# Layer 0's scan: delta is summed by TensorE and copied by ScalarE, and GpSimd makes four of sixteen products with C

## What was changed

TensorE adds the four terms in PSUM by multiplying each with the identity (`delta_sum`, eight float32 matmuls of 512 columns, two after each of the groups 4 to 7). ScalarE brings the two halves to memory (`take_delta`, after groups 6 and 8). GpSimd no longer adds terms within the scan; it makes the products with C of groups 6 and 9 beside 2 and 13, and `delta_u` goes from after group 10 to after 11. The argument of softplus for a step is computed earlier, from group 14 (TensorE) and 15 (ScalarE) of two steps before, and the other ScalarE and TensorE pieces change groups.

```diff
-        POOLED = (2, 13)
+        POOLED = (2, 6, 9, 13)
...
+                def delta_sum(h, first, t):
+                    pe.wait_ge(cb_up, t + 1)
+                    pe.wait_ge(tm_up, t + 1)
+                    pe.wait_ge(rl_up, t + 1)
+                    for tile in (TE, TU) if first else (TL, TX):
+                        ins = nc.tensor.matmul(PS[:, F_BANK + h, :], w("ident"), tile[:, h * CH:(h + 1) * CH],
+                                               start=tile is TE, stop=tile is TX)
+                    if not first:
+                        ins.then_inc(sum_mm, 1)
...
-                    if m in (0, 3):
+                    if any(4 * m <= n < 4 * m + 4 for n in POOLED):
                         pe.wait_ge(hp_up, by_pool(s, 4 * m + 3))
...
-                        if n == 0 and not last:
+                        if n == 0 and first:
                             pe.wait_ge(lo_up, s + 2)
-                            if first:
-                                pe.wait_ge(c3_up, (b + 1) * NGR + 2)
                             delta_arg(kn, loaded_u(b, cn, kn))
...
-                        if n == 2 and not last:
+                        if n == 0 and not last:
                             pe.wait_ge(xb_up, s + 2)
                             rows_b(kn, U[kn % 2])
+                        if n == 2 and not last:
+                            pe.wait_ge(bb_up, s + 2)
+                            rows_c(kn, U[kn % 2])
...
-                        if n == 5 and not last:
-                            pe.wait_ge(bb_up, s + 2)
-                            rows_c(kn, U[kn % 2])
-                        if n == 8 and not last:
-                            pe.wait_ge(cb_up, s + 2)
+                        if 4 <= n < 8 and not last:
+                            delta_sum(n // 6, n % 2 == 0, s + 1)
+                        if n == 9 and not last:
                             middle(s + 1)
                         if n == 10 and not last:
                             low_part(s + 1)
+                        if n == 14 and c * NDIR + k < STEPS - 2:
+                            pe.wait_ge(lo_up, s + 3)
+                            ca, ka = after(cn, kn)
+                            delta_arg(ka, loaded_u(b, ca, ka))
...
+                def take_delta(h, step):
+                    act.wait_ge(sum_mm, (b * (STEPS - 1) + step) * 2 + h + 1)
+                    ins = nc.scalar.copy(DL[:, h * CH:(h + 1) * CH], PS[:, F_BANK + h, :])
+                    if h:
+                        ins.then_inc(dl_up, 1)
...
+                        if n == 0:
+                            if first:
+                                argument(kn, s + 1)
+                                absolute(s + 1)
+                            exponential(s + 1)
                         if n == 1:
-                            argument(kn, s + 1)
-                            absolute(s + 1)
+                            take_b(kn, s + 1)
+                            one_plus(s + 1)
                         if n == 2:
-                            exponential(s + 1)
+                            logarithm(s + 1)
+                            one_minus(s + 1)
                         if n == 3:
-                            one_plus(s + 1)
-                            logarithm(s + 1)
-                        if n == 4:
-                            one_minus(s + 1)
-                            take_b(kn, s + 1)
-                        if n == 5:
+                            take_c(kn, s + 1)
                             positive(s + 1)
                         if n == 6:
-                            take_c(kn, s + 1)
-                        if n == 7:
+                            take_delta(0, c * NDIR + k)
+                        if n == 8:
+                            take_delta(1, c * NDIR + k)
                             act.wait_ge(s_in[k % 2], (b * (STEPS // 2) + c * 2 + k // 2 + 1) * 192)
                             high_part(s + 1)
-                        if n == 9:
+                        if n == 10:
                             middle(s + 1)
                         if n == 11:
                             low_part(s + 1)
+                        if n == 15 and c * NDIR + k < STEPS - 2:
+                            argument((kn + 1) % NDIR, s + 2)
+                            absolute(s + 2)
...
-                        if n == 8 and not last:
-                            small(s + 1)
-                        if n == 9 and not last:
-                            big(s + 1)
-                            delta(s + 1)
-                        if n == 10 and not last:
+                        if n == 9:
+                            times_c(k, 6, s)
+                        if n == 11 and not last:
                             delta_u(U[kn % 2], s + 1)
+                        if n == 12:
+                            times_c(k, 9, s)
```

More of the change, by code:

```diff
@@ L181, in layer0 @@
             sem(n) for n in ("arg_mm", "xb_up", "ab_up", "rl_up", "e_up", "u_up", "ln_up", "tm_up"))
+        sum_mm = sem("sum_mm")
         small_up, big_up, dl_up, du_up = sem("small_up"), sem("big_up"), sem("dl_up"), sem("du_up")
@@ L639, in one_plus @@
                     act.wait_ge(e_up, t + 1)
+                    act.wait_ge(du_up, t)
                     nc.scalar.activation(TU, TE, ACT.Identity, bias=w("one")).then_inc(u_up, 1)
@@ L643, in logarithm @@
                     act.wait_ge(u_up, t + 1)
+                    act.wait_ge(du_out, (t + 1) * 16)
                     nc.scalar.activation(TL, TU, ACT.Ln).then_inc(ln_up, 1)
@@ L840, in delta @@
                 def delta(t):
-                    pool.wait_ge(small_up, t + 1)
-                    pool.wait_ge(big_up, t + 1)
+                    pool.wait_ge(small_up, b + 1)
+                    pool.wait_ge(big_up, b + 1)
                     pool.wait_ge(lo_up, t + 1)
```

## What the kernel has to compute

```python
delta = jax.nn.softplus(dts)
A = -jnp.exp(A_logs).reshape(KDIR, D_INNER, D_STATE)

def step(h, inp):
    d, u, b, c = inp
    dA = jnp.exp(d[..., None] * A)
    h = dA * h + (d * u)[..., None] * b[:, :, None, :]
    y = jnp.sum(h * c[:, :, None, :], axis=-1)
    return (h, y)
...
_, ys = lax.scan(step, h0, seq)
```

## Baseline

| what | us |
|---|---|
| time, median of 3 | 7107.54 |
| the profiled execution's own time | 7115.53 |
| its span | 7113.7 |
| VectorE busy (share) | 5314.9 (75%) |
| TensorE matmul busy | 5115.4 (72%) |
| GpSimd busy | 4017.6 (56%) |
| ScalarE busy | 3566.0 (50%) |
| of 400 us inside one image's scan, busy: VectorE / GpSimd / TensorE / ScalarE | 379.01 / 358.15 / 245.25 / 242.76 |

### Its profile

One profiled execution on the slowest core, in us unless ns is written; L12 is line 12 of the kernel. 1 busy time (PEld: TensorE's weight loads), 2 busy tenths in 40 slices (PEclk: granted clock), 3 DMA queues, 4 the chain that ended last, 5 costly groups with the idle time before them and its releaser, 6 DMA issues. The chain is left out here.

```text
span 7113.7 us, 68385 instructions
## 1 busy us (share of the span) xinstructions
PE 5115.4 (72%) x17862; PEld 2144.7 (30%) x17862; DVE 5314.9 (75%) x4767; ACT 3566.0 (50%) x6085; POOL 4017.6 (56%) x2121
## 2 busy tenths in 40 slices
PE   6666657666667666667666666787789899999789
PEld 2111112111112111112111112444444433444468
DVE  7999987999987999987999985555556522789421
ACT  5566656666656566656566654445521165322430
POOL 3888963888963888863988862020035500567200
PEclk8777878777878777878777778888899999999865
DMA  4777754777754777754777751000000000000024
GB/s 135 182 180 180 179 140 121 183 179 178 179 140 120 183 178 178 179 142 117 184 180 177 179 130 65 1 1 7 0 7 0 7 3 0 1 0 0 15 74 151
DMA packets 222539, 756.73 MB, mean 106 GB/s; under 512 B 32880, under 2 KB 33008, under 8 KB 219120
## 3 DMA queue, kind: packets, MB, share of 16 engines
q1 hardware_dynamic: 222192, 752.96, 41.8%
HBM read 633.29 MB, written 67.11 MB: 98 GB/s over the span
## 5 line engine op out<-in xcount | busy, mean ns | idle before, releaser
L853 POOL TENSOR_TENSOR l_R<-l_R 128x1024 f32<-128x1024 f32 x1024 | 2389.5, 2354 | 403.1 <-ACT l_AB L610 195.1
L966 DVE TENSOR_TENSOR_SCAN l_PS<-l_PS,l_HL,l_R 128x1024 f32<-128x1024 f32 x896 | 2108.1, 2353 | 231.1 <-ACT l_PS L676 98.6
L368 PE MATMUL l_PS<-l_S,l_SEL 96*128 96x512 bf16 x2048 | 787.6, 475 | 1419.2 <-ACT l_HL L689 1256.6
L676 ACT ACTIVATE l_PS<-l_PS,l_A 128x512 f32<-128x512 f32 x2048 | 1268.5, 658 | 901.9 <-PE l_PS L368 901.8
L972 DVE TENSOR_TENSOR l_R<-l_PS,l_R 128x1024 f32<-128x1024 f32 x896 | 1097.6, 1225 | 31.0
L368 PEld LDWEIGHTS l_PS<-l_S,l_SEL 96*128 96x128 bf16 x2048 | 139.3, 104 | 2228.1 <-ACT l_HL L689 1935.5
L398 PE MATMUL l_PS<-l_R,l_W 128*32 128x512 f32 x4096 | 615.5, 728 | 20.0 <-DVE l_R L972 20.0
L339 PE MATMUL l_PS<-l_R,l_W 128*128 128x512 f32 x1024 | 591.8, 708 | 47.7 <-ACT l_HI L660 47.7
L1659 POOL TENSOR_TENSOR l2f_H<-l2f_PR 128x512 f32<-128x512 f32 x128 | 161.8, 1264 | 713.3 <-DVE l2f_PR L1742 707.8
L1972 POOL TENSOR_TENSOR l3a_H<-l3a_SQ 128x512 f32<-128x512 f32 x128 | 271.6, 2122 | 461.3 <-DVE l3a_SQ L2072 461.3
L689 ACT COPY l_HL<-l_PS 128x1 f32<-128x1 f32 x896 | 144.4, 161 | 501.9 <-DVE l_R L972 500.9
(11 more groups left out here) (342 smaller groups left out, 8868.8 us busy)
## 6 DMA issues: line engine op xcount, KB each, us to landing
l_R<-l_du SPq DMA_DIRECT2D x1024, 512.0 KB, 6.4
l_du<-l_R SPq DMA_DIRECT2D x64, 512.0 KB, 2.8
l_R<-l_u SPq DMA_DIRECT2D x56, 512.0 KB, 9.8
l_R<-xT SPq DMA_DIRECT2D x8, 2048.0 KB, 8.5
l_S<-l_HI SPq DMA_DIRECT2D x256, 64.0 KB, 2.3
l_S<-l_MID SPq DMA_DIRECT2D x256, 64.0 KB, 5.4
l_S<-l_LO SPq DMA_DIRECT2D x256, 64.0 KB, 6.0
l_u<-l_R SPq DMA_DIRECT2D x32, 512.0 KB, 8.9
```

The costliest lines, as they stand in the source:

```text
L368: nc.tensor.matmul(PS[:, 2 * (n % 2) + h, :], SEL[0:96, r * P:(r + 1) * P], S[:, k % 2, q, h * CH:(h + 1) * CH], start=True, stop=True).th ...
L676: ins = nc.scalar.activation(bank, bank, ACT.Exp, scale=A[:, k * NG + g:k * NG + g + 1])
L853: nc.gpsimd.tensor_tensor(DBU[n % BRING], DUB[n % DRING], BB[k % 2], ALU.mult).then_inc(dbu_up, 1)
L966: nc.vector.tensor_tensor_scan(to[:, ::turn], h[:, ::turn], DBU[n % BRING][:, ::turn], HL[:, k * NG + g:k * NG + g + 1], ALU.mult, ALU.add ...
```

## Measured

The kernel now needs 5.8% more time.

The kernel with the change takes 7514.42 us (median of 4 runs, 7511.48 to 7520.27), the kernel before 7106.78 us beside it: a ratio of 1.0576, with a 95% interval of 1.0557 to 1.0594. That is 408 us slower, or 6.4 us for each of the 64 steps. It lies outside the predicted range, on the forecast side.

A forecast was written before the change was run, and what follows sets the result against it. The prediction took VectorE to set the scan's pace and summed -2.45 + 2 + 1.5 + 1 to +2 us a step, some +120 us. It forecast 7215 us, range 7010 to 7320.

The forecast's parts named there:

- the forecast side: Whole kernel: slower by over 0.2%, chance 0.71; faster by over 0.2% had 0.24, within 0.2% had 0.05.
- What bounds the scan: VectorE sets the pace: 54.8 us of scans and products in a 57.1 us step, about 3 us idle.
- GpSimd stays out of it: GpSimd trades three additions of 2.35 us for two products in the scan and stays below VectorE.
- The mechanism: The price is in the loop refilling two PSUM slots, where TensorE and ScalarE work in order between groups.
- the sum of the waits: VectorE's step: -2.45 for two products, +2, +1.5 and +1 for delays, giving +2 us a step, some +120 us.
- The places after groups 9 and 10: TensorE's middle part and add_y, then a wait before the low part: 2 to 3 us VectorE idle, 0.9 before.
- The low part's late landing: The low part is ready later against the scans, delaying the next step's first scan: 1.5 us a step added.
- ScalarE's bunched pieces: ScalarE's pieces, bunched after groups 15 to 3 with three after group 2, add about 1 us a step.
- The way to the other side: TensorE's eight added matmuls keep its clock up, waits stay 3 us a step: about 6955 us; faster had 0.24.

## Afterwards

### Why the prediction had the side right and the size wrong

The prediction was slower, 7215 us (7010 to 7320); measured were 7514.42 us, against 7106.78 us before. In what follows scan n is VectorE's scan of group n, and a refill is the pair of matmuls by which TensorE writes the next group's delta into one of two PSUM slots, for ScalarE to exponentiate. The middle part, the low part, an add_y and the sum of the four terms are TensorE's other work between refills. The steps of the prediction:

- **What bounds the scan: right for the kernel before.** VectorE set the pace, with 54.8 us of work and about 2.5 us of waits in a step of 57 us. Two products of 1.225 us left it, and its busy time fell by 136 us. With the change its waits are 11.4 us a step.
- **GpSimd stays out of it: right.** With the products of groups 6 and 9 put back on VectorE the kernel took 7499.27 us, 15 us less than with the change, and the step was as long.
- **The mechanism: right.** The prediction put the price in the refill of the two slots: TensorE and ScalarE work in program order, so what stands between two refills delays a scan. The main cause of the slowdown is this order on TensorE, above all at two places: the sum's matmuls with an add_y behind them after group 4, and the middle part with an add_y behind it after group 9. Moving one add_y from after group 9 to after group 8, with no other change, brought 158 of the 408 us back (7356.36 us); part of that came from the clock, as the middle part then ran in its fast form. Cutting the sum to one of its four terms brought 124 us (7390.19 us), and both together 258 us (7256.74 us).
- **The step that failed: the sum of the waits.** It was -2.45 + 2 + 1.5 + 1 = +2 us a step, and measured were +6.4. It left out the pile after group 4 altogether. Two matmuls of the sum (3.62 us at TensorE's lower level, 1.88 at the upper) and an add_y of about 2 us stand there ahead of the refill of group 7, whose scan comes early because GpSimd takes group 6's product. The waits of scans 6 and 7 rose from 0.6 to 3.0 us a step, about 150 us in all, for which the prediction had nothing. With the sum cut to one term they fell to 0.8 us.
- **The places after groups 9 and 10 were too small.** The term was +2 us; forecast were 2 to 3 us of idle there, and measured were 5.1 (3.2 ahead of scan 12, 2.0 ahead of scan 13), against 0.5 before. The middle part was priced at 2.5 us, its form at the upper level, although the prediction itself speaks of its slow form. It takes 4.2 us on average with the change, and the kernel before already ran it at the lower level after a stretch in which TensorE mostly waited:

```profile
1731.47 1.03 PE L368 MATMUL l_PS<-l_S,l_SEL 96*128 96x512 bf16 x2 [2.96 <-ACT l_HL L689]
1732.29 3.62 PE L339 MATMUL l_PS<-l_R,l_W 128*128 128x512 f32 x4
1735.71 1.06 PE L339 MATMUL l_PS<-l_HI,l_SEL 128*128 128x512 bf16 x2
```

- **The low part's late landing, 1.5 us a step: wrong.** It cost nothing. The waits ahead of it had delayed VectorE so much that the DMA was in time: scan 0 waited 0.3 us a step before and not at all after. The 1.36 us that the prediction read there was the longest such wait among the 11 steps, not a typical one. The delays on one path don't add up with those that they hide. It showed only once other waits were gone: with TensorE's low part moved behind group 13's refill, scan 13's wait of 1.6 us vanished, scans 14 to 2 waited 1.3 us more, and the time stayed (7195.82 against 7201.08 us).
- **ScalarE's bunched pieces, 1 us a step: about right in size.** Spreading them brought 56 us, 0.9 us a step, on a kernel with the two piles already reduced. The waits of scans 3 to 5 rose by 1.5 us with the change, of which this explains the part at scan 5.
- **The way to the other side: the clock was not the saviour.** The prediction's way to a faster kernel was that the added matmuls keep TensorE at its upper level and spare the middle part its slow form. The granted clock did rise, from 0.79 to 0.84 in the middle of the scan. But the middle part's float32 matmuls took 1.88 us in none of the 60 steps that have them in the scan, before or after (3.45 and 3.48 us on average), and the sum after group 4 ran at the lower level in 27 of 60.

The side was forecast by a sum with two large errors that point opposite ways: too little for TensorE's piles, and 1.5 us for a wait that did not come. Without that 1.5 us the sum would have been only +0.55 us a step. The forecast time was also a little below its own sum: 2.05 us over 64 steps are 131 us, or about 7239 us, and 7215 was said.

The corrected sum, from waits a step: scans 3 to 5 +1.5, 6 and 7 +2.4, 8 to 12 +2.7, 13 +2.0, 14 to 2 +0.4, less 2.45 for the products, is about 6.5 us, or some 415 us over 64 steps. Measured are 408.

The Trainium skill, page "PSUM — Partial Sum Buffer", section "Engine vs sequencer instructions", says that ScalarE's queue is strictly first in, first out and that TensorE's matmuls start and complete in program order. The trace agrees: the refill of group 7 starts at 1826.57 us, right behind the add_y and not before it, and the column copy of group 3 stands 3 us behind three other pieces on ScalarE.

What stays open: about 90 us over the kernel before remain with both piles reduced, ScalarE spread and the low part later. The idle in that run sits ahead of scans 3 to 5 (1.9 us, 1.0 before) and 14 to 2 (2.3 us, 0.4 before). The trace of that run shows one more place of the same kind ahead of scan 3: after group 0 the matmuls for B take 3.62 us at TensorE's lower level, the refill of group 3 behind them starts at 1809.61 us, 4.2 us after that of group 2, and scan 3, which comes early because GpSimd takes group 2's product, waits 1.99 us (1.7 us on average). No run moved them, so this is read and not shown by an experiment. How much comes from the argument of softplus being taken two steps ahead was not tried, and the full sum of four terms at better places was not run.

### What to carry to other kernels

Where several engines refill a ring of two slots in turn, work moved onto an engine with a low busy share isn't free: write down, for each interval between two refills, all that the in-order engine has to do there and how long the consumer takes, and look for intervals with two pieces. An interval that becomes shorter, because the consumer's second operation went to another engine, belongs in that list. Price matmuls at the clock level that the trace shows at that place, and don't add a delay late on a path to one earlier on it that already hides it.

### What the runs showed of the hardware that was not expected

- The same two float32 matmuls of 512 columns take 1.88 us at TensorE's upper level and 3.62 at the lower. Within one kernel scan 7 waits 3.74 us in one step and 1.76 in the next; the sum ahead of its refill was 1.74 us shorter in the second.
- Moving a piece of work into a wait of TensorE also made the work behind it faster: with the add_y after group 8 the middle part took 1.88 and 0.59 us at group 9, where it had taken 3.62 and 1.06, and the granted clock over 1600 to 2000 us was 0.86 and not 0.84. By contrast, leaving out three of the sum's four terms lowered it from 0.84 to 0.80. The Trainium skill, page "TensorE: Matmul & The Clock Gate", section "What's actually happening", puts this down to a gate that sets the clock by how busy the array has recently been; the traces agree in direction, with these numbers.
